# A selective scan whose decay goes to PSUM, with one PSUM tile each for the spread of C and the sum over states

## The diff under test

The scan's decay tile moves from SBUF to PSUM and has two buffers in place of four, so ScalarE's exp waits for the scan two units back in place of four. ps_c and ps_y, each of two buffers, keep one each. With one ps_c the spread of unit n+1 waits until hc of unit n is done (before: hc of unit n-1). With one ps_y the first sum of a group waits until `finish` of the group before is done; that wait now stands behind the spread of unit 1. `finish` writes the skip term into ps_y in place of y, and its last product reads ps_y in place of y.

```diff
-    NB, R, NH_ = 8, 4, 4
+    NB, R, NH_, RD = 8, 4, 4, 2
...
-        decay = s.sb("decay", [P, R, L])
...
-        ps_c = s.ps("ps_c", [P, 2, L])
-        ps_y = s.ps("ps_y", [P, B, L])
+        decay = s.ps("decay", [P, RD, L])
+        ps_c = s.ps("ps_c", [P, L])
+        ps_y = s.ps("ps_y", [P, L])
...
-                    act.wait_ge(scan_ok, Z + g * N + n + 1)
-                    nc.scalar.activation(decay[:, n % R, :], delta[:, b, :], ACT.Exp, scale=a_cur[:, b, n:n + 1]).then_inc(exp_ok, 1)
+                    act.wait_ge(scan_ok, Z + g * N + n + 1 + R - RD)
+                    nc.scalar.activation(decay[:, n % RD, :], delta[:, b, :], ACT.Exp, scale=a_cur[:, b, n:n + 1]).then_inc(exp_ok, 1)
...
-                nc.vector.tensor_tensor_scan(h[:, n % NH_, :], decay[:, n % R, :], inp[:, n % R, :], 0.0,
+                nc.vector.tensor_tensor_scan(h[:, n % NH_, :], decay[:, n % RD, :], inp[:, n % R, :], 0.0,
...
                 dve.wait_ge(sum_ok, Z + (g + 1) * N + R)
+                dve.wait_ge(cur_ok, Z + (g + 1) * 2)
+                nc.vector.scalar_tensor_tensor(out=ps_y[:, :], in0=u[:, b, :], scalar=d_cur[:, b:b + 1], in1=ps_y[:, :],
+                                               op0=ALU.mult, op1=ALU.add).then_inc(skip_ok, 1)
                 dve.wait_ge(y_out[b], Z + c * 16)
-                dve.wait_ge(cur_ok, Z + (g + 1) * 2)
-                nc.vector.scalar_tensor_tensor(out=y[:, b, :], in0=u[:, b, :], scalar=d_cur[:, b:b + 1], in1=ps_y[:, b, :],
-                                               op0=ALU.mult, op1=ALU.add).then_inc(skip_ok, 1)
                 dve.wait_ge(skip_ok, Z + g + 1)
-                nc.vector.tensor_tensor(y[:, b, :], y[:, b, :], sz[:, b, :], ALU.mult).then_inc(fin_ok, 1)
+                nc.vector.tensor_tensor(y[:, b, :], ps_y[:, :], sz[:, b, :], ALU.mult).then_inc(fin_ok, 1)
...
-                    nc.vector.tensor_tensor(hc[:, n % R, :], h[:, n % NH_, :], ps_c[:, n % 2, :], ALU.mult).then_inc(hc_ok, 1)
+                    nc.vector.tensor_tensor(hc[:, n % R, :], h[:, n % NH_, :], ps_c[:, :], ALU.mult).then_inc(hc_ok, 1)
...
-                pe.wait_ge(hc_ok, Z + (c * B + b) * N + n + NH_ - 1)
+                pe.wait_ge(hc_ok, Z + (c * B + b) * N + n + NH_)
...
-                pe.wait_ge(fin_ok, Z + g - 1 + FIN)
                 for n in range(N):
                     if n + 1 < N:
                         spread(c, b, n + 1)
                     elif after:
                         spread(*after, 0)
+                    if n == 0:
+                        pe.wait_ge(fin_ok, Z + g + FIN)
                     pe.wait_ge(hc_ok, Z + g * N + n + NH_ + 1)
```

More of the change, by code:

```diff
@@ L652, in spread @@
                     pe.wait_ge(g_in[b], Z + (c + 1) * G_LOADS * 16)
-                pe.wait_ge(hc_ok, Z + (c * B + b) * N + n + NH_ - 1)
+                pe.wait_ge(hc_ok, Z + (c * B + b) * N + n + NH_)
                 for half in range(L // 512):
-                    last = nc.tensor.matmul(ps_c[:, n % 2, half * 512:half * 512 + 512], sel[:, n % 4, :],
+                    last = nc.tensor.matmul(ps_c[:, half * 512:half * 512 + 512], sel[:, n % 4, :],
                                             cs[:, b, n // 4, half * 512:half * 512 + 512], start=True, stop=True)
@@ L669, in group @@
                         spread(*after, 0)
+                    if n == 0:
+                        pe.wait_ge(fin_ok, Z + g + FIN)
                     pe.wait_ge(hc_ok, Z + g * N + n + NH_ + 1)
                     for half in range(L // 512):
-                        last = nc.tensor.matmul(ps_y[:, b, half * 512:half * 512 + 512], ident[:, :],
+                        last = nc.tensor.matmul(ps_y[:, half * 512:half * 512 + 512], ident[:, :],
                                                 hc[:, n % R, half * 512:half * 512 + 512], start=(n == 0), stop=(n == N - 1))
```

## The computation

```python
def step(state, inp):
    u, dlt, Bs, Cs = inp
    dA = jnp.exp(dlt.reshape(b, NC, DPG)[..., None] * A_g)
    du = (dlt * u).reshape(b, NC, DPG)
    state = dA * state + du[..., None] * Bs[:, :, None, :]
    y = jnp.einsum('bgdn,bgn->bgd', state, Cs).reshape(b, D_INNER)
    return (state, y)
init = jnp.zeros((b, NC, DPG, D_STATE), jnp.float32)
_, ys = jax.lax.scan(step, init, (u_t, d_t, B_t, C_t))
y = ys.transpose(1, 0, 2)
y = y + x.transpose(0, 2, 1) * D_param
y = y * jax.nn.silu(z)
```

## Where the time went without the edit

| what | before |
|---|---|
| time, median of 3 (lowest, highest) | 3526.39 us (3526.03, 3532.5) |
| span of the profiled execution | 3523.7 us |
| scan stage, first to last start of the scan L611 | 399.2 to 1593.4 us |
| VectorE busy, 500 to 1000 us | 499.79 of 500 us |
| TensorE busy, 500 to 1000 us | 330.24 of 500 us, granted clock 0.83 |
| TensorE busy, 1000 to 1500 us | 340.63 of 500 us, granted clock 0.81 |
| GpSimd busy, 500 to 1000 us | 273.50 of 500 us |
| ScalarE busy, 500 to 1000 us | 124.19 of 500 us |
| DMA share and rate, 500 to 1000 us | 0.53, 159 GB/s |
| GpSimd inp L596, min / median / max | 2335 / 2357 / 4361 ns, x256 |
| VectorE scan L611, min / median / max | 2256 / 3645 / 4419 ns, x256 |
| VectorE finish, skip term L620 | mean 1269 ns |
| VectorE finish, times silu(z) L623 | mean 3208 ns |

### One profiled run, no edit

One profiled execution on the slowest core, in us unless ns is written; L12 is line 12 of the kernel. 1 busy time (PEld: TensorE's weight loads), 2 busy tenths in 40 slices (PEclk: granted clock), 3 DMA queues, 4 the chain that ended last, 5 costly groups with the idle time before them and its releaser, 6 DMA issues. The chain is left out here.

```text
span 3523.7 us, 35905 instructions
## 1 busy us (share of the span) xinstructions
PE 2638.4 (75%) x10577; PEld 1670.9 (47%) x10577; DVE 2204.6 (63%) x2430; ACT 999.8 (28%) x1600; POOL 1071.8 (30%) x582
## 2 busy tenths in 40 slices
PE   7999366666666666667469779699999769369992
PEld 3444122222222222225345357589889657258881
DVE  5777599999999999996610053467667521211113
ACT  4444222222222222222011021355555221012220
POOL 1112475555555555550210010300000012233334
PEclk9999678888788888788779989799999879679996
DMA  3443755445544456525520145953251431356776
GB/s 137 162 157 126 250 160 150 134 141 190 168 159 146 134 150 188 175 95 179 219 106 24 56 172 203 268 143 71 62 125 51 174 113 46 117 202 240 243 242 230
DMA packets 252369, 537.85 MB, mean 153 GB/s; under 512 B 20564, under 2 KB 83300, under 8 KB 251588
## 3 DMA queue, kind: packets, MB, share of 16 engines
q1 hardware_dynamic: 240084, 494.68, 43.9%
q0 software_dynamic: 12144, 41.43, 3.1%
HBM read 376.46 MB, written 159.57 MB: 152 GB/s over the span
## 5 line engine op out<-in xcount | busy, mean ns | idle before, releaser
L672 PE MATMUL scan_ps_y<-scan_hc,scan_ident 128*128 128x512 f32 x1024 | 666.6, 786 | 397.5 <-DVE scan_hc L635 397.1
L611 DVE TENSOR_TENSOR_SCAN scan_h<-scan_decay,scan_inp 128x1024 f32<-128x1024 f32 x256 | 865.5, 3385 | 36.3 <-POOL scan_inp L596 36.3
L596 POOL TENSOR_TENSOR scan_inp<-scan_du,scan_b_bc 128x1024 f32<-128x1024 f32 x256 | 692.1, 2711 | 546.3 <-DVE scan_h L611 492.4
L672 PEld LDWEIGHTS scan_ps_y<-scan_hc,scan_ident 128*128 128x128 f32 x1024 | 212.8, 228 | 713.8 <-DVE scan_hc L635 543.1
L582 ACT ACTIVATE scan_decay<-scan_delta,scan_a_cur 128x1024 f32<-128x1024 f32 x256 | 293.7, 1148 | 889.2 <-DVE scan_h L611 889.2
L1398 PE MATMUL att_ps_o<-att_pT,att_v 128*128 128x128 f32 x2304 | 304.3, 278 | 0.0
L635 DVE TENSOR_TENSOR scan_hc<-scan_h,scan_ps_c 128x1024 f32<-128x1024 f32 x256 | 303.4, 1190 | 0.0
L1398 PEld LDWEIGHTS att_ps_o<-att_pT,att_v 128*128 128x128 f32 x2304 | 281.9, 194 | 1.3 <-issue 0.6
L1433 ACT ACTIVATE att_p<-att_sm,att_low 128x128 f32<-128x128 f32 (+7 forms) x256 | 198.8, 777 | 183.0 <-DVE att_low L1470 137.2
L1498 DVE COPY att_pT<-att_ps_t 128x512 f32<-128x512 f32 (+3 forms) x256 | 151.3, 591 | 128.0 <-PE att_ps_t L1384 125.4
L1470 DVE CUSTOM_DVE_ANT_0 att_sm<-att_ps_s,att_mask 128x128 f32<-128x128 f32 (+7 forms) x256 | 192.3, 751 | 48.1 <-PE att_ps_s L1371 47.9
(11 more groups left out here) (277 smaller groups left out, 4135.6 us busy)
## 6 DMA issues: line engine op xcount, KB each, us to landing
scan_b_bc<-s_b SPq DMA_DIRECT2D x256, 512.0 KB, 8.9
att_q<-s_q SPq DMA_DIRECT2D x32, 512.0 KB, 13.2
att_kT<-s_k SPq DMA_DIRECT2D x32, 512.0 KB, 14.8
s_xs<-att_zeros POOLq DMA_DIRECT2D x31, 512.0 KB, 12.1
moe_xs<-s_xs SPq DMA_DIRECT2D x31, 512.0 KB, 3.7
moe_wg<-in_wg SPq DMA_DIRECT2D x31, 512.0 KB, 3.9
moe_wu<-in_wu SPq DMA_DIRECT2D x31, 512.0 KB, 4.8
moe_wd<-in_wd SPq DMA_DIRECT2D x31, 512.0 KB, 5.5
```

The costliest lines, as they stand in the source:

```text
L596: nc.gpsimd.tensor_tensor(inp[:, n % R, :], du[:, b, :], b_bc[:, k, :], ALU.mult).then_inc(inp_ok, 1)
L611: nc.vector.tensor_tensor_scan(h[:, n % NH_, :], decay[:, n % R, :], inp[:, n % R, :], 0.0, ALU.mult, ALU.add).then_inc(scan_ok, 1)
L672: last = nc.tensor.matmul(ps_y[:, b, half * 512:half * 512 + 512], ident[:, :], hc[:, n % R, half * 512:half * 512 + 512], start=(n == 0), ...
```

## Expected

VectorE was taken to bound the scan stage, busy 499.79 of 500 us. Terms 283 + 30 - 59 - 15 summed to 239 us less; it said 261 less, 3265 us, range 3205 to 3345.

## Measured

New time over old: 0.9248, so faster.

The kernel became faster: 3264.53 us (3263.42 to 3265.95, 4 runs) against 3529.06 us before (3526.03 to 3532.5, 4 runs), a ratio of 0.9248 with a 95% interval of 0.9235 to 0.9261. The profiled execution's span fell from 3523.7 to 3261.7 us, by 262.0 us. The scan stage, from the first start of the scan to the last, fell from 1194.2 us (399.2 to 1593.4) to 930.0 us (396.3 to 1326.3), by 264.2 us: the whole gain is there.

The account below looks back on a forecast made before the run.

Parts of the forecast that it names:

- The scan falls to 2.28 us each, worth 283 us: Scan stage, VectorE: with decay in PSUM each scan drops from a mean of 3.385 to 2.28 us, 283 us less.
- The last product of finish falls by the same mechanism, 30 us: Last product of `finish`: falls from 3.21 to about 1.2 us, 30 us less over 15 groups.
- A fifth of the stage runs at half clock and there TensorE holds up every unit, 59 us given back: Scan stage: in a fifth of 256 units TensorE at half clock takes 4.5 us against VectorE's 3.35, 59 us more.
- One ps_y costs up to 1 us a group, 15 us: Group turns: the single ps_y holds each group's first sum until `finish`, up to 1 us more each, 15 us.
- One ps_c lets no spread run ahead: Scan stage, TensorE: the single ps_c lets no spread run ahead; no separate size was given.
- ScalarE's exp and the DMAs cost nothing: Scan stage: exp (1.15 us) has a whole unit and costs nothing; DMA share rises from 0.53 to about 0.72 and holds.
- TensorE can catch up between slow stretches: Scan stage: the reason given for forecasting 261 us less where the terms summed to 239.

## Looking back

### Why the prediction was right

In what follows the spread is TensorE's copy of C to all partitions, into ps_c, and the sum its addition of a unit's hc into ps_y; a unit is one state of one group, and hc is VectorE's product with C.

The kernel took 3264.53 us where 3265 was forecast, and the main cause is the one forecast: before, the scan read both operands from SBUF, and so did GpSimd's product, and where the two met the later one waited. With decay in PSUM that ended: the scan's mean fell from 3385 to 2279 ns, 283.4 us over 256 scans, of the 264.5 us that the kernel gained in all (3529.06 - 3264.53); waits for TensorE took some of it back. With decay alone put back in SBUF, all else as changed, the kernel took 3527.89 us, the time of before (ratio 0.9994, 0.9984 to 1.0004), and the scan's mean was 3338 ns. With GpSimd's product cut to 64 of its 1024 columns in the kernel before, and decay still in SBUF, the scan took 2283 ns and the kernel 3213.24 us. The two together show the place of decay and GpSimd's product as one cause. The Trainium skill names what the two share (SBUF — State Buffer, "SBUF: two separate sides"): a VectorE instruction with two SBUF inputs and a GpSimd instruction that reads SBUF share one pair of ports, and the one that starts first keeps it for its whole length. By that rule the wait goes both ways, and the trace agrees: before, GpSimd's longest product was 4361 ns against a median of 2357, and after it 2362 ns. That it is the ports, and not something else that the two engines share, is what the page says; the runs show only who waits for whom and when.

Point by point:

- **The scan falls to 2.28 us each, worth 283 us.** Right: 2279 ns, 283.4 us.
- **The last product of finish falls by the same mechanism, 30 us.** Right: from 3208 to 1224 ns, 29.8 us over 15 groups.
- **A fifth of the stage runs at half clock and there TensorE holds up every unit, 59 us given back.** Wrong. The granted clock rose to 0.92, which is half clock in about a sixth of the time ((1 - 0.92) / 0.5), so the share was near; but it lay at the turns between groups, where TensorE is idle around `finish`. Some 230 of the 256 sums took 1.88 us, the first ones of the groups 3.40 to 3.78 and seven second ones up to 2.74; all of VectorE's 31 waits for a spread stand at the turns. As a cost of the steady units this term measured nothing. Its working also had 4.7 us for TensorE's unit at half clock in one sentence and 4.5 us in the term, without a reason; with 4.7 the term would have been 69 us.
- **One ps_y costs up to 1 us a group, 15 us.** The mechanism was right and the size was not: about 2.4 us a group, 35.7 us. The 1 us had no row behind it. At full clock this wait would have been some 0.36 us a group (an estimate: 1.93 us measured, less the 3.45 - 1.88 us by which the first sum was longer); but the first sum, after an idle time of about 5 us, took 3.40 to 3.78 us, and that is most of the 35.7. With TensorE's order changed so that the spread of unit 2 went ahead of the wait, the time fell by only 9 us, to 3255.27 us; with TensorE kept busy there as well, by matmuls repeated to no purpose, it was 3230.17 us, some 21 us less by the ratios to before (0.9223 and 0.9164).
- **One ps_c lets no spread run ahead.** It was named and given no price of its own. It costs 0.70 us at the end of each group, where two hc follow each other with no scan between: 16 x 0.70 = 11.2 us.
- **ScalarE's exp and the DMAs cost nothing.** Right: no wait of VectorE for either inside the stage; the DMA share rose from 0.53 to between 0.63 and 0.66, less than the 0.72 forecast, and the exp took 1118 ns of a unit of 3.31 us.

So 74 us were taken off for what is given back, and 49.6 us were (46.9 us of waits and 2.7 us on hc). Beside 283 and 30 these terms summed to 239 us, and the step to 261 was made by judgement, "TensorE can catch up between slow stretches", not by a row. The sum alone would have given 3287 us. The error in it is known: the term for the slow clock in steady units was 59 us too large, and against it stood 20.7 us too little for the single ps_y, 11.2 us for the single ps_c that had no price and 2.7 us on hc. That the forecast of 3265 us came out within 1 us of the measured time is therefore luck in the last 22 us; the 283 and the 30 us are not.

### What to carry to other kernels

- When VectorE and GpSimd both work through SBUF tiles, compare the minimum of an instruction with its mean. A minimum of 2256 ns under a mean of 3385 ns for one shape is 289 us over 256 scans, readable before the change, and 283.4 us of it were won; hc beside the same products, with one operand in PSUM, never took more than 1220 ns, and that was the sign of where to put the operand.
- Here moving one of the two operands to PSUM was worth it even at the price of the other PSUM tiles' second buffers (283.4 us on the scan against 46.9 us of waits). Price that loss where the pipeline turns (last unit, first unit, `finish`), not in its steady part.
- Price a matmul that follows an idle time of TensorE by rows of such matmuls, not by the stage's mean clock: here the mean was 0.92, but the first sums after some 5 us of idle time took 3.40 to 3.78 us in place of 1.88.

### What the runs showed of the hardware that was not expected

- Matmuls issued to no purpose paid. In the kernel with the spread of unit 2 ahead of the wait for `finish`, TensorE had 0.60 us of matmuls from 630 to 635 us, and the granted clock was 0.50 in the 5 us after that. With the spreads repeated around `finish` the clock stayed at 1.00; 8 matmuls took 3.70 us in place of 6.45, and the kernel's ratio to before went from 0.9223 to 0.9164, about 21 us.
- ScalarE's exp of 128 x 1024 f32 took 1118 ns (median) into PSUM and 1148 ns into SBUF, also with decay alone put back in SBUF. The Trainium skill (ScalarE: Activation LUTs, "Step-by-step: what each stage is for") calls PSUM the faster destination for ScalarE; the trace agrees, by 30 ns, and here it lay on nobody's path.
